# A two-layer graph attention kernel: three of four edges folded by TensorE in the first layer, two of them in one matmul per group, and the small logit operations moved into the next tile

## The chip, the cores and the metric

The kernel runs on one core of one Trainium2 chip. The metric is the time of one execution in microseconds on the device, the median of three runs. The engines are named as in the profile: PE is TensorE, DVE is VectorE, ACT is ScalarE, POOL is GpSimd and SP is SyncE, which issues plain transfers. Each engine has its own instruction stream and runs it in order; engines wait for each other on semaphores.

## The reference

A graph has 625 nodes with 768 features and 10000 edges. Two attention layers (8 heads in the first, 1 in the second) are computed, each of this form:

```python
fs = (x @ Ws + bs).reshape(-1, H, D)
fd = (x @ Wd + bd).reshape(-1, H, D)
e = jax.nn.leaky_relu(fs[src] + fd[dst], 0.2)
logits = jnp.einsum('ehd,hd->eh', e, attn)
m = jax.ops.segment_max(logits, dst, num_segments=N)
ex = jnp.exp(logits - m[dst])
denom = jax.ops.segment_sum(ex, dst, num_segments=N)
out = jax.ops.segment_sum((ex / denom[dst])[:, :, None] * fs[src], dst, num_segments=N)
```

An ELU, a residual and a layer norm follow. All data are 32-bit floats.

## The kernel before

The kernel sorts the edges into quads: up to four edges (G = 4) with the same destination share a row. There are 43 tiles (QT = 43) of 128 quads, so that a tile has 128 partitions and on each of them four edges j = 0 to 3. Both layers pass through a projection (PE), a loop over the 43 tiles, and a combination of the quads of one node. The change lies in the first layer's loop. Three tiles are in flight: the buffers `gring` (source rows, 4 edges of 776 numbers) and `fring` (destination rows) are rings of three slots, so tile t + 3 takes the slot of tile t.

What one tile k of the first layer costs each engine, in the order of its stream:

- POOL (`sources`, `destinations`, `weigh3`): it issues the gathers of the tile three ahead and weighs one edge. Its stream for tile k is: `destinations(k+3)` (one gather, line 491, waits for tile k's `dlt`), `weigh3(k)` (line 517, edge 3 times its attention weight, waits for ACT's exponential), a wait for the sums of tile k, two source gathers for edges 0 and 1 (line 486), a second such wait, and two source gathers for edges 2 and 3.
- DVE (`logits`): `pair` (line 893) adds source and destination rows for two edges into `z`; `relu_weigh` (line 941) applies the rectifier and the attention vector to the two in place; the other pair follows in the same way. Then the sums of the products over the 96 features of each head: for edges 2 and 3 by a reduction (line 907), for edges 0 and 1 by a short reduction (line 911) of what PE has folded. A small addition (line 915), the maximum over the four edges (line 918) and the difference `dlt` (line 921) end the tile.
- PE (`fold`, `add_edge`): `fold` multiplies pieces of `z` by the identity and accumulates six of them in one bank of PSUM, which shortens the sum over 96 features to 16 (lines 1248 to 1251). `add_edge` (line 1265) accumulates the weighted rows of an edge in PSUM in two halves of 388 columns.
- ACT (`weigh`, `save`): the exponential of `dlt` (line 572), then edges 0, 1 and 2 times their weights, eight instructions each (line 577), then the copy of the previous tile's sums out of PSUM (lines 592 and 593).

Every f32 matmul shows as two records in the trace (688 of `add_edge` for 344 matmuls in each layer). The waits that tie POOL to PE stand in POOL's loop:

```python
po.wait_ge(dlt_ready[l], t - (RING - 1))
destinations(l, t, u)
if l == 0:
    weigh3(t - RING)
po.wait_ge(sum_mm[l], (t - RING) * G + 2)
sources(l, t, u, 0)
po.wait_ge(sum_mm[l], (t - RING) * G + 4)
sources(l, t, u, 1)
```

`sum_mm` counts finished `add_edge` calls, four to a tile. Their order is `ORDER[0] = (0, 1, 3, 2)`, and PE's stream for tile k is edge 0 of k, the fold of tile k + 1, then edges 1, 3 and 2 of k.

Of the kernel before, what the change touches and what calls it, by code (L numbers as in the profile page):

```python
# [18 lines left out]
def gnn_kernel(nc, x, src, dst, W1s, b1s, W1d, b1d, attn1, ln1_w, ln1_b,  # L19
# [5 lines left out]
    P = 128  # L25
    N, D = x.shape
# [29 lines left out]
    with ctx:  # L56
# [18 lines left out]
        ident = sb("ident", [P, P])  # L75
        redu = sb("redu", [P, 2, H1])
        lgt = sb("lgt", [P, G, H1])
# [199 lines left out]
        fd_up = sem("fd_up")  # L277
        max_known = sem("max_known")
        folded = sem("folded")
        loop_step = [sem(f"loop_step{l}") for l in range(2)]  # L280
# [17 lines left out]
        heads = (H1, 1)  # L298
        PER = (6, 4)
        FOLD = 6  # L300
        ORDER = ((0, 1, 3, 2), (0, 1, 2, 3))
        params = ((W1s, b1s, W1d, b1d, attn1, ln1_w, ln1_b), (Wos, bos, Wod, bod, attno, lno_w, lno_b))
# [128 lines left out]
        def _(po):  # L431
# [88 lines left out]
            for l in range(2):  # L520

                first_gathers(l)
                for t in range(RING, QT):
                    u = t % RING
                    po.wait_ge(dlt_ready[l], t - (RING - 1))
                    destinations(l, t, u)
                    if l == 0:
                        weigh3(t - RING)
                    po.wait_ge(sum_mm[l], (t - RING) * G + 2)
                    sources(l, t, u, 0)  # L530
                    po.wait_ge(sum_mm[l], (t - RING) * G + 4)
                    sources(l, t, u, 1)
# [125 lines left out]
        def _(ve):  # L658
# [216 lines left out]
            def logits(l, t, u, trip, first=False):  # L875
# [20 lines left out]
                if l == 0:  # L896
                    if not first:
                        ve.wait_ge(folded, t)
                    a01 = pair(0, ROW)
                    need(a01)  # L900
                    relu_weigh(0).then_inc(z_ready, 1)
                    ve.wait_ge(rows_in_b[l][u], (trip + 1) * 32)
                    a23 = pair(1, ROW)
                    need(a23)
                    b23 = mark(relu_weigh(1))
                    need(b23)
                    r23 = mark(nc.vector.tensor_reduce(redu[:, :, :],  # L907
                                                       z[:, 2:4, 0:D].rearrange("p j (h d) -> p j h d", h=H),
                                                       axis=AX.X, op=ALU.add))
                    ve.wait_ge(folded, t + 1)  # L910
                    nc.vector.tensor_reduce(lgt[:, 0:2, :],  # L911
                                            ps[:, 6, 0:2 * D // FOLD].rearrange("p (j h n) -> p j h n", j=2, h=H),
                                            axis=AX.X, op=ALU.add).then_inc(fold_read, 1)
                    need(r23)
                    g23 = mark(tt(lgt[:, 2:4, :], redu[:, :, :], z[:, 2:4, D:ROW], ALU.add))  # L915
                    ve.wait_ge(fold_read, t + 1)
                    need(g23)
                    m = mark(nc.vector.tensor_reduce(maxima(l, t), lgt[:, :, :].rearrange("p g h -> p h g"),
                                                     axis=AX.X, op=ALU.max))
                    need(m)  # L920
                    tt(dlt[:, u, :, :], lgt[:, :, :], bc(maxima(l, t), 1, G), ALU.subtract).then_inc(dlt_ready[l], 1)
                else:
# [11 lines left out]
                    for j in range(2, G):  # L934
                        mark(dot(u, j))
                assert k[0] == per

            def relu_weigh(half):
# [185 lines left out]
            for l in range(2):  # L1124
# [9 lines left out]
                for t in range(LOOPS * RING, QT):  # L1134
                    logits(l, t, t % RING, t // RING)
                if l:
                    ve.wait_ge(loop_step[l], QT * PER[l])
# [16 lines left out]
        def _(te):  # L1154
# [84 lines left out]

            def fold(t, first=False):  # L1240

                te.wait_ge(z_ready, t + 1)
                if not first:
                    te.wait_ge(fold_read, t)
                for j in range(2):
                    parts = z[:, j, 0:D].rearrange("p (h f n) -> p f h n", h=H1, f=FOLD)
                    to = ps[:, 6, j * (D // FOLD):(j + 1) * (D // FOLD)].rearrange("p (h n) -> p h n", h=H1)
                    mm(to, ident[:, :], parts[:, 0, :, :], start=True, stop=False, skip_group_check=True)
                    mm(to[:, :, 0], ident[:, :], z[:, j, D:ROW], start=False, stop=False, skip_group_check=True)
                    for f in range(1, FOLD):  # L1250
                        last = mm(to, ident[:, :], parts[:, f, :, :], start=False, stop=(f == FOLD - 1),  # L1251
                                  skip_group_check=True)
                last.then_inc(folded, 1)
# [24 lines left out]
            def sums(l, t, u, first=False, above=None):  # L1278

                add_edge(l, t, u, 0, first)  # L1280
                if l == 0:
                    fold(t + 1)
                add_edge(l, t, u, 1)
                if above is not None:
# [27 lines left out]
            for l in range(2):  # L1312
# [10 lines left out]
                if l == 0:  # L1323
                    fold(0, True)
                else:
                    lift(0, 0, 0)
                    lift(1, 1, 0)
# [79 lines left out]
```

## Time and profile before

| | us |
|---|---|
| median of 3 runs | 1261.33 (1257.1 to 1261.66) |
| the profiled execution | 1258.79 |
| its span, from the first to the last instruction | 1257.1 |
| time outside the span | 1.7 |

The profile names instructions by engine, line and tile, with the busy time of each group. Busy shares of the whole span (PE 81%, DVE 79%, ACT 45%, POOL 54%) are means over stages with different limits: sorting and the first projection until about 140 us, the first layer's tiles until about 575 us, the combination until about 670 us, and the same again for the second layer. The figure PEclk is the clock that TensorE was granted, 1.00 being 2.4 GHz and 0.50 being 1.2 GHz.

### The profile page before, as it was taken

To read this page: it belongs to the slowest core of one execution; us is meant where nothing else is said; L and a number is where in the kernel's file an instruction comes from. 1 tells how busy PE (TensorE), PEld (TensorE's weight loads), DVE (VectorE), ACT (ScalarE), POOL (GpSimd) and SP (SyncE) were. 2 spreads that over 40 slices of the span, in tenths; PEclk is the share of its full clock that TensorE was granted. 3 is DMA by queue.
4 is the path that set the end of the run, shared out by engine and by line. 5 is a ranking of instruction groups with operands and counts; after the bars stand their busy time and mean duration, and the time that the engine had idled before them with its cause. 6 is when DMAs were issued, how large, how long until landed. Compare 5 with 4: busy or idle time off the path is not lost.

```text
span 1257.1 us, 14948 instructions
## 1 busy us (share of the span) xinstructions
PE 1023.3 (81%) x4289; PEld 670.6 (53%) x4290; DVE 989.2 (79%) x1456; ACT 561.0 (45%) x1525; POOL 673.7 (54%) x552
## 2 busy tenths in 40 slices
PE   3799388888888888886994995689998989979930
PEld 2565365555656655553884663344444444448830
DVE  5564699999999999997886733799999999972264
ACT  1000277777777777774004000356655566640030
POOL 1076578888888888880000002577777777710022
PEclk9699699999999999998897998699999999999975
DMA  7212667767767767652005013588888888840011
GB/s 252 96 54 59 208 169 202 200 194 200 200 190 197 199 200 199 196 175 75 1 0 200 26 64 127 184 262 262 264 262 254 271 267 263 264 136 5 0 38 49
DMA packets 46612, 203.04 MB, mean 162 GB/s; under 512 B 9142, under 2 KB 9768, under 8 KB 46328
## 3 DMA queue, kind: packets, MB, share of 16 engines
q0 software_dynamic: 35776, 170.96, 45.5%
q1 hardware_dynamic: 10808, 31.73, 7.0%
q8 instruction: 14, 0.23, 0.1%
q14 instruction: 14, 0.11, 0.0%
HBM read 190.43 MB, written 12.23 MB: 161 GB/s over the span
## 4 chain that ended last, share of the span: by engine, by line
PE 41%; DVE 29%; issue 17%; ACT 5%; DMA 5%; POOL 1%; DVEq 1%; SPq 0%; ACTq 0%; POOLq 0%
DVE z L893 12%; PE ps L1177 12%; PE ps L1306 11%; PE ps L1265 10%; DVE z L941 6%; PE ps L1275 5%; ACT gring L585 3%; DMA vres<-in_x_dram 2%; DVE lgt L911 1%; DMA gring<-fs_table,srcq 1%; DVE lgt L915 1%; PE ps L1309 1%; ACT dlt L581 1%; POOL gring L486 1%; DMA fd_table<-vres 1%
## 5 line engine op out<-in xcount | busy, mean ns | idle before, releaser
L486 POOL DMA_INDIRECT gring<-fs_table,srcq x344 | 430.9, 1253 | 333.0 <-DMA fs_table<-vres 192.8
L1265 PE MATMUL ps<-gring,ident 128*128 128x388 f32 x1376 | 501.6, 503 | 87.5 <-POOL gring L517 36.7
L1265 PEld LDWEIGHTS ps<-gring,ident 128*128 128x128 f32 x1376 | 249.7, 191 | 298.5 <-POOL gring L517 61.5
L577 ACT ACTIVATE gring<-gring 128x96 f32<-128x96 f32 x1032 | 278.7, 360 | 1.4
L893 DVE TENSOR_TENSOR z<-gring,ps 128x1540 f32<-128x1540 f32 x86 | 151.1, 1757 | 32.5 <-PE ps L1275 32.3
L893 DVE TENSOR_TENSOR z<-gring,fring 128x1552 f32<-128x1552 f32 x86 | 153.5, 1785 | 13.7 <-DMA fring<-fd_table,dstrow 10.1
L1177 PE MATMUL ps<-gring,vres 128*128 128x384 f32 x480 | 162.3, 499 | 2.4 <-ACT vres L564 2.0
L946 DVE SCALAR_TENSOR_TENSOR z<-z,a 128x770 f32<-128x770 f32 x172 | 158.5, 959 | 1.5
L941 DVE SCALAR_TENSOR_TENSOR z<-z,a 128x1536 f32<-128x1536 f32 x86 | 152.3, 1771 | 2.9
L1306 PE MATMUL ps<-vres,gring 128*128 x564 | 147.9, 403 | 4.0 <-DVE gring L1045 3.5
L585 ACT ACTIVATE gring<-gring,dlt 128x776 f32<-128x776 f32 x172 | 147.9, 930 | 1.4
L491 POOL DMA_INDIRECT fring<-fd_table,dstrow x86 | 110.2, 1281 | 38.8 <-issue 25.3
L1177 PEld LDWEIGHTS ps<-gring,vres 128*128 128x128 f32 x480 | 93.1, 196 | 66.6 <-issue 8.0
L1251 PE MATMUL ps<-z,ident 128*128 128x128 f32 x860 | 119.5, 287 | 0.0
L1306 PEld LDWEIGHTS ps<-vres,gring 128*128 128x128 f32 x564 | 103.2, 197 | 16.0 <-issue 5.3
L1251 PEld LDWEIGHTS ps<-z,ident 128*128 128x128 f32 x860 | 105.5, 196 | 0.0
L1275 PE MATMUL ps<-fring,ident 128*128 128x512 f32 (+1 forms) x172 | 66.1, 508 | 20.3 <-DMA fring<-fd_table,dstrow 12.8
L634 ACT ACTIVATE vres<-vres 128x768 f32<-128x768 f32 x10 | 8.3, 833 | 162.3 <-DVE vres L1061 162.3
L482 POOL DMA_INDIRECT srcq<-src_win,gmax x43 | 41.8, 972 | 71.2 <-DVE gmax L849 58.4
L907 DVE TENSOR_REDUCE redu<-z 128x16 f32<-128x1536 f32 x43 | 75.4, 1753 | 1.5
L517 POOL TENSOR_TENSOR gring<-gring 128x768 f32<-128x768 f32 x43 | 65.8, 1530 | 9.9 <-ACT gring L572 9.1
L581 ACT ACTIVATE dlt<-neglog,gmax 128x4 f32<-128x4 f32 x43 | 13.0, 301 | 128.7 <-DVE gmax L951 128.7
(212 smaller groups left out, 767.7 us busy)
## 6 DMA issues: line engine op xcount, KB each, us to landing
gring<-fs_table,srcq POOLq DMA_INDIRECT x344, 4.7
fs_table<-vres SPq DMA_DIRECT2D x10, 388.0 KB, 2.4
fd_table<-vres SPq DMA_DIRECT2D x10, 388.0 KB, 2.4
gring<-in_L_gnn_W1s_dram SPq DMA_DIRECT2D x1, 2304.0 KB, 9.4
gring<-in_L_gnn_W1d_dram SPq DMA_DIRECT2D x1, 2304.0 KB, 20.9
gring<-in_L_gnn_Wos_dram SPq DMA_DIRECT2D x1, 2304.0 KB, 11.3
gring<-in_L_gnn_Wod_dram SPq DMA_DIRECT2D x1, 2304.0 KB, 16.7
h_saved<-vres SPq DMA_DIRECT2D x1, 1920.0 KB, 8.7
```

Source lines behind the costliest of these rows:

```text
L486: po.indirect_dma_start(gring[:, u, j, :], None, fs_table[l], bass.IndirectOffsetOnAxis(ap=srcq[:, t, j:j + 1], axis=0))\
L491: po.indirect_dma_start(fring[:, u, :], None, fd_table[l], bass.IndirectOffsetOnAxis(ap=dstrow[:, t:t + 1], axis=0))\
L577: last = nc.scalar.activation(part, part, ACT.Copy, scale=gring[:, u, j, D + h:D + h + 1])
L585: nc.scalar.activation(gring[:, u, j, :], gring[:, u, j, :], ACT.Copy, scale=dlt[:, u, j, 0:1]).then_inc(prod_ready[l], 1)
L893: return mark(tt(z[:, two, 0:wide], gring[:, u, two, 0:wide], bc(fd, 1, 2), ALU.add))
L941: return nc.vector.scalar_tensor_tensor(two, two, 0.0, bc(a08[:, 0:D], 1, 2), ALU.max, ALU.mult)
L946: return nc.vector.scalar_tensor_tensor(row, row, 0.0, a08[:, :], ALU.max, ALU.mult, accum_out=neglog[:, u, j:j + 1])
L1177: last = mm(ps[:, b + hf, 0:D // 2], hT[:, k, c * P:(c + 1) * P], wts[:, m, k, hf * (D // 2):(hf + 1) * (D // 2)], start=(k == 0), stop=(k ...
L1251: last = mm(to, ident[:, :], parts[:, f, :, :], start=False, stop=(f == FOLD - 1), skip_group_check=True)
L1265: last = mm(ps[:, 2 * u + hf, 0:HALF], ident[:, :], gring[:, u, j, hf * HALF:(hf + 1) * HALF], start=(at == 0), stop=(at == G - 1), skip_g ...
L1275: last = mm(psf[:, 3072 + a:3072 + b], ident[:, :], fring[:, u, a:b], start=True, stop=True)
L1306: mm(psf[:, ds(C * D + k * third, third)], cb["hot"][:, u, :], row[:, k * third:(k + 1) * third], start=False, stop=False, skip_group_chec ...
```

## The change

In the first layer three edges are folded by PE instead of two, in two parts: `fold(t, 0)` takes edges 0 and 1 together, each matmul with 256 columns where there were two of 128; `fold(t, 1)` takes edge 2. DVE's reduction is left for edge 3 alone. The reduction of the folded part, the maximum and `dlt` of tile t - 1 move to tile t: the first two (`late_largest`) behind the first `pair`, the last (`late_difference`) behind the first `relu_weigh`. PE's order of edges becomes 0, 3, 1, 2 with `fold(t + 1, 0)` ahead of all four and `fold(t + 1, 1)` behind the second, and POOL's first wait counts three sums of the tile instead of two.

```diff
-        redu = sb("redu", [P, 2, H1])
+        redu = sb("redu", [P, 1, H1])
...
-        PER = (6, 4)
+        PER = (4, 4)
         FOLD = 6
-        ORDER = ((0, 1, 3, 2), (0, 1, 2, 3))
+        ORDER = ((0, 3, 1, 2), (0, 1, 2, 3))
...
-                    po.wait_ge(sum_mm[l], (t - RING) * G + 2)
+                    po.wait_ge(sum_mm[l], (t - RING) * G + (3, 2)[l])
                     sources(l, t, u, 0)
                     po.wait_ge(sum_mm[l], (t - RING) * G + 4)
...
                     if not first:
-                        ve.wait_ge(folded, t)
+                        ve.wait_ge(folded, 2 * t - 1)
                     a01 = pair(0, ROW)
+                    if not first:
+                        late_largest(t - 1)
                     need(a01)
                     relu_weigh(0).then_inc(z_ready, 1)
+                    if not first:
+                        late_difference(t - 1, (u - 1) % RING)
                     ve.wait_ge(rows_in_b[l][u], (trip + 1) * 32)
                     a23 = pair(1, ROW)
                     need(a23)
-                    b23 = mark(relu_weigh(1))
...
+                    relu_weigh(1).then_inc(z_ready, 1)
+                    ve.wait_ge(z_ready, 2 * t + 2)
+                    r3 = mark(nc.vector.reduce_sum(redu[:, 0, :], z[:, 3, 0:D].rearrange("p (h d) -> p h d", h=H),
+                                                   axis=AX.X))
+                    need(r3)
+                    mark(tt(lgt[:, 3, :], redu[:, 0, :], z[:, 3, D:ROW], ALU.add))
...
+            def late_largest(t):
+
+                ve.wait_ge(folded, 2 * t + 2)
+                nc.vector.tensor_reduce(lgt[:, 0:3, :],
+                                        ps[:, 6, 0:3 * D // FOLD].rearrange("p (j h n) -> p j h n", j=3, h=H1),
+                                        axis=AX.X, op=ALU.add).then_inc(fold_read, 1)
+                ve.wait_ge(fold_read, t + 1)
+                ve.wait_ge(loop_step[0], (t + 1) * PER[0])
+                nc.vector.tensor_reduce(maxima(0, t), lgt[:, :, :].rearrange("p g h -> p h g"),
+                                        axis=AX.X, op=ALU.max).then_inc(max_ready, 1)
+
+            def late_difference(t, u):
+
+                ve.wait_ge(max_ready, t + 1)
+                tt(dlt[:, u, :, :], lgt[:, :, :], bc(maxima(0, t), 1, G), ALU.subtract).then_inc(dlt_ready[0], 1)
...
+            def fold(t, half, first=False):
+
+                te.wait_ge(z_ready, 2 * t + half + 1)
+                if half == 0 and not first:
                     te.wait_ge(fold_read, t)
...
+                js = (slice(0, 2), slice(2, 3))[half]
+                n = js.stop - js.start
+                parts = z[:, js, 0:D].rearrange("p j (h f n) -> p f j h n", h=H1, f=FOLD)
...
             def sums(l, t, u, first=False, above=None):
 
+                if l == 0:
+                    fold(t + 1, 0)
                 add_edge(l, t, u, 0, first)
+                add_edge(l, t, u, 1)
                 if l == 0:
-                    fold(t + 1)
-                add_edge(l, t, u, 1)
+                    fold(t + 1, 1)
...
                 add_edge(l, t, u, 2)
                 add_edge(l, t, u, 3)
```

On PE, this is what stands in the second tile of the first layer before the change; `z` holds the products to be folded, `gring` the weighted rows, and `prod3_ready` is what POOL's `weigh3` signals:

```order
L1265 MATMUL ps<-gring,ident 128x388 [waits prod_ready0]
L1265 MATMUL ps<-gring,ident 128x388
L1248 MATMUL ps<-z,ident 128x128 [waits fold_read,z_ready]
L1249 MATMUL ps<-z,ident 128x8
L1251 MATMUL ps<-z,ident 128x128 x5
L1248 MATMUL ps<-z,ident 128x128
L1249 MATMUL ps<-z,ident 128x8
L1251 MATMUL ps<-z,ident 128x128 x5
L1265 MATMUL ps<-gring,ident 128x388 [waits prod_ready0]
L1265 MATMUL ps<-gring,ident 128x388
L1265 MATMUL ps<-gring,ident 128x388 [waits prod3_ready]
L1265 MATMUL ps<-gring,ident 128x388
```

Edge 2 follows these rows. The same tile on PE in the changed kernel begins so, and edge 2 follows again:

```order
L1263 MATMUL ps<-z,ident 128x256 [waits fold_read,z_ready]
L1264 MATMUL ps<-z,ident 128x16
L1266 MATMUL ps<-z,ident 128x256 x5
L1280 MATMUL ps<-gring,ident 128x388 [waits prod_ready0]
L1280 MATMUL ps<-gring,ident 128x388
L1280 MATMUL ps<-gring,ident 128x388 [waits prod3_ready]
L1280 MATMUL ps<-gring,ident 128x388
L1263 MATMUL ps<-z,ident 128x128 [waits z_ready]
L1264 MATMUL ps<-z,ident 128x8
L1266 MATMUL ps<-z,ident 128x128 x5
L1280 MATMUL ps<-gring,ident 128x388 [waits prod_ready0]
L1280 MATMUL ps<-gring,ident 128x388
```

The edge that waits for `weigh3` has moved from third to second place, and the fold of edge 2 now stands between it and edge 1.

On DVE, the second tile of the first layer before the change:

```order
L893 TENSOR_TENSOR z<-gring,fring 128x1552 [waits folded,rows_in_a0_1]
L941 SCALAR_TENSOR_TENSOR z<-z,a 128x2x768 [waits loop_step0]
L893 TENSOR_TENSOR z<-gring,fring 128x1552 [waits rows_in_b0_1]
L941 SCALAR_TENSOR_TENSOR z<-z,a 128x2x768 [waits loop_step0]
L907 TENSOR_REDUCE redu<-z 128x16 [waits loop_step0]
L911 TENSOR_REDUCE lgt<-ps 128x16 [waits folded]
L915 TENSOR_TENSOR lgt<-redu,z 128x16 [waits loop_step0]
L918 TENSOR_REDUCE gmax<-lgt 128x8 [waits loop_step0,fold_read]
L921 TENSOR_TENSOR dlt<-lgt,gmax 128x32 [waits loop_step0]
```

and in the changed kernel:

```order
L894 TENSOR_TENSOR z<-gring,fring 128x1552 [waits folded,rows_in_a0_1]
L935 TENSOR_REDUCE lgt<-ps 128x24 [waits folded]
L940 TENSOR_REDUCE gmax<-lgt 128x8 [waits loop_step0,fold_read]
L951 SCALAR_TENSOR_TENSOR z<-z,a 128x2x768 [waits loop_step0]
L946 TENSOR_TENSOR dlt<-lgt,gmax 128x32 [waits max_ready]
L894 TENSOR_TENSOR z<-gring,fring 128x1552 [waits rows_in_b0_1]
L951 SCALAR_TENSOR_TENSOR z<-z,a 128x2x768 [waits loop_step0]
L912 TENSOR_REDUCE redu<-z 128x8 [waits z_ready]
L915 TENSOR_TENSOR lgt<-redu,z 128x8 [waits loop_step0]
```

Rows L935, L940 and L946 belong to the tile before; the reduction of PSUM gives 24 numbers instead of 16, the one of `z` 8 instead of 16. POOL's stream is the same row for row, but for the number of sums that its first wait counts.

## Rows read from the trace of the kernel before

**Rows 1.** Busy time per engine in one stretch: PE, PEld, DVE, ACT, POOL, PEclk, DMA.
```profile
300.00:350.00 50.00, 44.40 (x220) 29.93 (x220) 48.32 (x46) 37.33 (x135) 43.02 (x31) 1.00 0.71 199
```

**Rows 2.** Timeline of POOL: weigh3 of tile 1, one later cycle, weigh3 of tile 39 (start, length).
```profile
168.69 1.49 POOL L517 TENSOR_TENSOR gring<-gring 128x768 f32<-128x768 f32 x1
...
410.21 1.49 POOL L517 TENSOR_TENSOR gring<-gring 128x768 f32<-128x768 f32 x1
413.15 2.05 POOL L486 DMA_INDIRECT gring<-fs_table,srcq  x1 [0.31 <-issue]
...
550.60 1.48 POOL L517 TENSOR_TENSOR gring<-gring 128x768 f32<-128x768 f32 x1
```

**Rows 3.** Timeline of DVE: head and tail of one tile, and the next tile's first instruction.
```profile
412.61 1.77 DVE L893 TENSOR_TENSOR z<-gring,fring 128x1552 f32<-128x1552 f32 x1 [0.29 <-issue]
...
419.69 1.75 DVE L907 TENSOR_REDUCE redu<-z 128x16 f32<-128x1536 f32 x1
421.36 0.41 DVE L911 TENSOR_REDUCE lgt<-ps 128x16 f32<-128x256 f32 x1
421.69 0.32 DVE L915 TENSOR_TENSOR lgt<-redu,z 128x16 f32<-128x16 f32 x1
422.15 0.21 DVE L918 TENSOR_REDUCE gmax<-lgt 128x32 f32 x1
...
422.50 1.77 DVE L893 TENSOR_TENSOR z<-gring,fring 128x1552 f32<-128x1552 f32 x1
```

**Rows 4.** Timeline of PE and ACT in the same tile (records of matmuls; x8 is two edges).
```profile
411.75 2.87 PE L1265 MATMUL ps<-gring,ident 128*128 128x388 f32 x8 [0.74 <-POOL gring L517]
412.61 6.48 ACT L577 ACTIVATE gring<-gring 128x96 f32<-128x96 f32 x24
414.90 1.57 PE L1265 MATMUL ps<-gring,ident 128*128 128x388 f32 x4 [0.27 <-ACT gring L577]
416.31 0.41 PE L1248 MATMUL ps<-z,ident 128*128 128x128 f32 x2
417.89 0.39 PE L1248 MATMUL ps<-z,ident 128*128 128x128 f32 x2
419.46 1.47 PE L1265 MATMUL ps<-gring,ident 128*128 128x388 f32 x4
```

**Rows 5.** Groups by line, 168 to 562 us: busy, mean ns | idle before, releaser.
```profile
L486 POOL DMA_INDIRECT gring<-fs_table,srcq x156 | 221.9, 1422 | 43.9 <-issue 43.9
L517 POOL TENSOR_TENSOR gring<-gring 128x768 f32<-128x768 f32 x40 | 59.2, 1481 | 0.7
L491 POOL DMA_INDIRECT fring<-fd_table,dstrow x39 | 57.0, 1461 | 11.9 <-issue 11.9
```

**Rows 6.** Timeline in the second layer: gathers beside an addition that reads PSUM.
```profile
882.12 2.77 PE L1265 MATMUL ps<-gring,ident 128*128 128x388 f32 x8
882.25 0.94 POOL L486 DMA_INDIRECT gring<-fs_table,srcq  x1 [0.30 <-issue]
882.32 1.76 DVE L893 TENSOR_TENSOR z<-gring,ps 128x1540 f32<-128x1540 f32 x1 [0.29 <-PE ps L1275]
...
885.16 1.61 POOL L486 DMA_INDIRECT gring<-fs_table,srcq  x1 [0.72 <-PE ps L1265]
```

**Rows 7.** Timeline of PE, combination: six records of 256 columns, then two of 8.
```profile
604.85 1.54 PE L1306 MATMUL ps<-vres,gring 128*128 x6
606.23 0.28 PE L1309 MATMUL ps<-vres,gring 128*128 x2
606.37 1.54 PE L1306 MATMUL ps<-vres,gring 128*128 x6
```

**Rows 8.** Timeline of PE at the start of the first layer's tiles.
```profile
151.59 2.96 PE L1265 MATMUL ps<-gring,ident 128*128 128x388 f32 x4 [5.02 <-ACT gring L577]
...
158.41 4.08 PE L1265 MATMUL ps<-gring,ident 128*128 128x388 f32 x12
```

**Rows 9.** Busy time per engine around that point, columns as in the first group.
```profile
148.00:149.00 1.00, 0.00 (x0) 0.00 (x0) 1.00 (x1) 1.00 (x1) 0.69 (x2) 1.00 0.97 267
150.00:151.00 1.00, 0.00 (x0) 0.00 (x0) 1.00 (x1) 1.00 (x5) 0.97 (x2) 0.50 0.93 317
156.00:157.00 1.00, 1.00 (x10) 1.00 (x9) 1.00 (x1) 0.00 (x0) 0.00 (x0) 0.84 0.00 0
```

More of the change, by code:

```diff
@@ L278, in gnn_kernel @@
         max_known = sem("max_known")
+        max_ready = sem("max_ready")
         folded = sem("folded")
@@ L904, in logits @@
                     need(a23)
-                    b23 = mark(relu_weigh(1))
[L906 to L921, printed above, removed]
+                    relu_weigh(1).then_inc(z_ready, 1)
[4 more added lines that the diff above has]
+                    mark(tt(lgt[:, 3, :], redu[:, 0, :], z[:, 3, D:ROW], ALU.add))
                 else:
@@ L1135, in _ @@
                     logits(l, t, t % RING, t // RING)
-                if l:
+                if l == 0:
+                    late_largest(QT - 1)
+                    late_difference(QT - 1, (QT - 1) % RING)
+                else:
                     ve.wait_ge(loop_step[l], QT * PER[l])
@@ L1238, in _ @@
             transposes(0, 2)
-            def fold(t, first=False):
-                te.wait_ge(z_ready, t + 1)
-                if not first:
+            def fold(t, half, first=False):
+                te.wait_ge(z_ready, 2 * t + half + 1)
+                if half == 0 and not first:
                     te.wait_ge(fold_read, t)
[L1245 to L1252, printed above, removed]
+                js = (slice(0, 2), slice(2, 3))[half]
+                n = js.stop - js.start
+                parts = z[:, js, 0:D].rearrange("p j (h f n) -> p f j h n", h=H1, f=FOLD)
+                to = ps[:, 6, js.start * (D // FOLD):js.stop * (D // FOLD)]
+                to = to.rearrange("p (j h n) -> p j h n", j=n, h=H1)
+                mm(to, ident[:, :], parts[:, 0, :, :, :], start=True, stop=False, skip_group_check=True)
+                mm(to[:, :, :, 0], ident[:, :], z[:, js, D:ROW], start=False, stop=False, skip_group_check=True)
+                for f in range(1, FOLD):
+                    last = mm(to, ident[:, :], parts[:, f, :, :, :], start=False, stop=(f == FOLD - 1),
+                              skip_group_check=True)
                 last.then_inc(folded, 1)
@@ L1278, in sums @@
             def sums(l, t, u, first=False, above=None):
+                if l == 0:
+                    fold(t + 1, 0)
                 add_edge(l, t, u, 0, first)
+                add_edge(l, t, u, 1)
                 if l == 0:
-                    fold(t + 1)
-                add_edge(l, t, u, 1)
+                    fold(t + 1, 1)
                 if above is not None:
@@ L1323, in _ @@
                 if l == 0:
-                    fold(0, True)
+                    fold(0, 0, True)
+                    fold(0, 1)
                 else:
```

## The prediction

> **What bounds the kernel now.** I first read the busy time by stretch. In the middle of the first layer [rows 1] DVE is busy 48.3 of 50 us and PE 44.4, at a granted clock of 1.00, the 2.4 GHz level. POOL shows 43.0, which looks like slack. The timeline of POOL takes that back: from one `weigh3` to the next it waits for no other engine. Its gaps are put down to "issue" (0.28 us a source gather, 43.9/156; 0.30 a destination gather, 11.9/39 [rows 5]), and gaps and work fill the cycle: 4 x (1.422 + 0.28) + (1.461 + 0.305) + 1.481 = 10.06 us. The cycle itself, from tile 1 to tile 39, is (550.60 - 168.69) / 38 = 10.05 us [rows 2]. DVE's tile is as long (412.61 to 422.50 is 9.89 us, to which the loop's turn every third tile adds [rows 3]). So two engines are full at once, and PE follows.
>
> They are full together because the one holds up the other. The gather issued at 413.15 takes 2.05 us and ends at 415.20, 0.82 us after DVE's `pair` (412.61 to 414.38) [rows 2, 3]. Beside an addition with one input in PSUM a gather takes 0.94 us [rows 6]. I read this as: POOL's gather can't pass while DVE runs an operation with both inputs in SBUF, and ends some 0.8 us behind it. The mean gather of the first layer, 1.422 us, is therefore 0.94 us of own work and the rest DVE's doing.
>
> **What the change removes from DVE and adds to PE.** The reduction of `z` halves: 1.75 us to about 0.88 (estimate: time by elements). The reduction of PSUM reads 384 numbers instead of 256. From 0.41 us for 256 and 1.75 for 1536 [rows 3] an element costs 1.05 ns, so it takes about 0.55. DVE's tile becomes 10.05 - 0.87 + 0.14 = 9.32 us. The moved maximum, difference and addition keep their length; behind a long operation their mutual waits vanish, worth at most 0.2 us (0.46 us from the addition's start to the maximum's, where the addition lasts 0.32). That bounds DVE between 9.1 and 9.3 us.
>
> On PE the cost goes by columns. Before, one edge's fold is 14 records and takes 417.89 - 416.31 = 1.58 us, two take 3.15 [rows 4], so 0.11 us a record. For 256 columns: six such records and two of 8 columns repeat every 1.52 us [rows 7]; less 2 x 0.11 this is 0.217 each. The two-edge fold then has 12 x 0.217 + 2 x 0.11 = 2.82 us: one matmul for two edges saves only 0.33. The third edge adds 1.58. PE's tile is 4 x 1.41 for the edges (414.90 to 416.31) + 2.82 + 1.58 = 10.04 us at most, without waits.
>
> **What the change moves: a ring through POOL and PE.** This is the term that decides. Before, POOL's first source gathers waited for edges 0 and 1, which don't need `weigh3`. They went out 0.16 us behind it, while PE did edges 3 and 2. Now three sums are counted, and PE's stream puts `weigh3`'s edge 3 and the new fold ahead of the third. So for every tile k, in order:
>
> - `weigh3(k)`: 1.48 us [rows 5];
> - PE starts edge 3 within 0.06 us (410.21 + 1.49 = 411.70 to 411.75 [rows 2, 4]): 1.41 us to the fold behind it;
> - fold of edge 2 of tile k + 1: 1.58 us;
> - edge 1: 1.57 us to its end [rows 4];
> - from PE's end to POOL's start 0.27 us (882.12 + 2.77 = 884.89 to 885.16 [rows 6]);
> - four source gathers with three gaps: 4 x 1.422 + 0.84 = 6.53 us;
> - the next destination gather with its gap, 1.77 us; then `weigh3(k + 1)`.
>
> No step can overtake another: POOL is in order, its wait needs edge 1, edge 1 stands behind edge 3, and edge 3 needs `weigh3`. POOL's own 9.78 us get 4.89 us of PE added: **14.67 us a tile** instead of 10.05. The second wait (four sums) is hidden: edge 2 ends 1.4 us behind edge 1, under the two gathers.
>
> The other moved waits cost nothing, since the ring covers them. Count from the end of edge 1 of tile k. The short fold ended 1.57 us earlier; DVE's reduction, maximum and first `relu_weigh` (0.55 + 0.3 + 1.76) bring the difference at about +1.3 us, which POOL's destination gather wants at +6.8. ACT has edge 0 weighed at about +3.8 (8 of 24 instructions in 6.48 us are 2.16 [rows 4]). DVE then does 4.9 us more and the next `pair`, and stands at the short fold's wait from about +8 to +13: some 5 us idle a tile. If that cover went, DVE's 9.3 us would be the limit.
>
> **The clock.** PE's idle time gathers in one place. After edge 1 come edge 2 (to +1.4), the two-edge fold (to +4.2) and edge 0 (to +5.7); then PE waits for `weigh3`, which ends at 0.27 + 9.78 = +10.05: 4.4 us idle in each tile. The trace has such a stretch: idle for 5.02 us up to 151.59 [rows 8], with 1.00 granted from 1.4 to 2.4 us into it and 0.50, that is 1.2 GHz, from 3.4 us on; it was full again after 156 [rows 9]. The edge and fold behind it took 158.41 - 151.59 = 6.82 us [rows 8], against 419.46 - 414.90 = 4.56 at the full clock [rows 4]: 2.26 us lost, on the very path of the ring. The bounds are 0 (the clock holds) and 4.56 us (all three steps at twice their time). I take 2.26, since 4.4 us lies beyond the 3.4 at which the clock had fallen. The tile is then 14.67 + 2.26 = **16.93 us**.
>
> **The sum.** The ring turns from `weigh3` of tile 0 to that of tile 39, 39 times; behind it no gathers are left, and start and tail I leave as they are. 39 x (16.93 - 10.05) = 268 us on the profiled execution's 1258.8 give **1527 us**. The median of the runs lies 2.5 us above that execution, which is nothing beside this.
>
> **A rule weighed.** Which price a gather has is open: 0.94 us beside nothing, 1.42 on average now, 2.05 at most in these rows. DVE will idle a third of the time, which speaks for less; but when POOL issues, DVE is in just those long operations, since both start from the same fold. I take 1.422. The Trainium skill (SBUF — State Buffer, "Who interferes with whom") says that `tensor_tensor` with both inputs in SBUF contends with GpSimd's reads, but was not seen to stall GpSimd's descriptor generation. By its second half gathers would cost 0.94 us throughout and the sum would be that of the third rival below. The trace differs from that half: 2.05 us beside the one `pair`, 0.94 beside the other. The measurement decides.
>
> **The rivals.**
>
> 1. *The clock holds.* If PE's idle stretch is shorter than worked out, or broken up, the tile is 14.67 us: 39 x 4.62 = 180, **1439 us**. For it speaks that 4.4 us is only 1 us beyond the fall, and that a quicker POOL shortens it.
> 2. *The clock never recovers.* Short of work, PE stays at 1.2 GHz: 14.67 + 4.56 = 19.2 us a tile, **1616 us**. Against it: some 9 us of dense matmuls a tile, and a recovery within 5 us in the trace.
> 3. *Gathers pass freely.* 5 x 0.94, with 3 x 0.28 + 0.305 of gaps, 1.48 and 4.89 make 12.2 us; PE's idle stretch shrinks to some 2 us and the clock holds. 39 x 2.17 = 85, **1343 us**.
> 4. *The other side: DVE sets the pace.* At 9.2 us a tile it gains 0.85 x 39 = 33: **1226 us**. It decides only if the ring falls below 9.2 us. With 4.89 us of PE and `weigh3` in it, the five gathers and their gaps would have 2.8 us, 0.57 each; the least in these rows is 0.94 alone. What remains is that I misread the ring's order.
> 5. *The change does nothing: PE sets the pace* at its 10.04 us, as full as DVE was. **1259 us**. It needs the same short ring.
>
> **How the numbers follow.** The forecast (ring with falling clock) has 0.50, the clock that holds 0.28, free gathers 0.08, the clock that stays low 0.05, a ring stretched otherwise 0.04, DVE's pace 0.03, no change 0.02. Gathers moved by 0.15 us each, up or down, shift the forecast by 0.75 x 39 = 29 us, and the clock's price from 2.26 to 2.7 adds 17; so its own range is 1490 to 1575. The range given holds it and the clock that holds with the same 29 us below: 1410 to 1575, leaving the free gathers and the extremes out, a little over 2 in 10 with the tails. A measurement of this kernel can tell about 0.5%, 6 us, from no change: faster 0.03, same 0.02, slower 0.95.
>
> **What would show it.** POOL's gap before the first source gather of a tile, now 0.16 us and put down to issue, should be 4.5 us or more and put down to PE's `add_edge`, 40 times. `weigh3` should follow itself every 14.7 to 17 us. DVE should stand some 5 us a tile at the reduction of PSUM, behind the fold. PE should wait some 4 to 5 us a tile for `weigh3`, with a granted clock well under 1.00 in 300 to 350 us if the forecast holds, and 1.00 if the first rival does. The two-edge fold should take 2.8 us at the full clock. The second layer should be unchanged. I am wrong if POOL's waits for `add_edge` in the first layer stay near zero, or if the tile stays near 10 us with them.

## The result and the profile after

| | us |
|---|---|
| before, median of 4 runs | 1260.57 (1257.1 to 1261.66) |
| after, median of 4 runs | 1542.13 (1538.18 to 1544.41) |
| ratio, with its 95% interval | 1.2236 (1.22 to 1.2272) |
| the profiled execution after, and its span | 1544.41, 1542.7 |

The changed kernel is 22% slower. The time is lost in the first layer: from its first `pair` to its last takes 712.5 us instead of 430.4, while the same stretch of the second layer takes 325.4 us against 326.1.

Three of the longest waits of the changed kernel, over the whole span (engine and line, what it waited for, total us, times, longest; 40 of the 78 in the first row, with 265 us, fall in the first layer):

```profile
POOL gring L487 <- PE ps L1280: 299.7, 78, 7.8
DVE lgt L935 <- PE ps L1266: 271.6, 42, 8.4
PE ps L1280 <- POOL gring L518: 203.1, 40, 5.6
```

POOL's source gathers wait for PE's edges, PE's edges wait for POOL's `weigh3`, and DVE waits for PE's fold. Two engines that wait for each other in every tile are a ring. The busy time by stretch (PE, PEld, DVE, ACT, POOL, PEclk, DMA) answers to [rows 1] in its first row and to [rows 9] in the others:

```profile
300.00:350.00 50.00, 33.62 (x127) 22.40 (x126) 25.93 (x26) 22.39 (x81) 28.74 (x18) 0.90 0.40 119
412.00:413.00 1.00, 0.00 (x0) 0.00 (x0) 0.17 (x1) 0.14 (x1) 0.99 (x1) 1.00 0.51 211
414.00:415.00 1.00, 0.46 (x1) 0.46 (x2) 0.00 (x0) 0.00 (x0) 0.49 (x1) 0.50 0.67 255
421.00:422.00 1.00, 1.00 (x4) 0.59 (x4) 0.77 (x3) 0.00 (x0) 0.00 (x0) 1.00 0.00 0
```

No engine is full any more: PE is busy 33.6 of 50 us, DVE 25.9, POOL 28.7. The clock shows 1.00 while PE stands idle, 0.50 (1.2 GHz) where it takes up work again at 414.5, and 1.00 once more from 421.

The groups by line from 200 to 820 us (busy, mean ns | idle before, releaser) answer to [rows 5] in the first three rows:

```profile
L487 POOL DMA_INDIRECT gring<-fs_table,srcq x144 | 210.9, 1464 | 270.7 <-PE ps L1280 237.8 <-issue 32.9
L518 POOL TENSOR_TENSOR gring<-gring 128x768 f32<-128x768 f32 x36 | 64.6, 1795 | 0.6
L492 POOL DMA_INDIRECT fring<-fd_table,dstrow x36 | 64.0, 1779 | 11.0 <-issue 11.0
L912 DVE TENSOR_REDUCE redu<-z 128x8 f32<-128x768 f32 x36 | 34.3, 953 | 1.2
L935 DVE TENSOR_REDUCE lgt<-ps 128x24 f32<-128x384 f32 x36 | 20.1, 558 | 246.5 <-PE ps L1266 246.5
L894 DVE TENSOR_TENSOR z<-gring,fring 128x1552 f32<-128x1552 f32 x72 | 129.7, 1802 | 41.4 <-DMA gring<-fs_table,srcq 41.4
```

These rows give a tile's account. POOL waits 237.8 / 36 = 6.6 us for PE. Its own part is 4 x 1.464 + 32.9 / 36 + 11.0 / 36 + 1.779 + 1.795 = 10.65 us. The sum, 17.25 us, is what passes from `weigh3` to `weigh3`: tile 1 has it at 171.53, tile 39 at 827.77, 17.27 us apart on average.

One turn of the ring on the timeline (start, length; the engines mixed in order of time, short rows and ACT's left out):

```profile
402.76 1.76 DVE L951 SCALAR_TENSOR_TENSOR z<-z,a 128x1536 f32<-128x1536 f32 x1
403.38 1.99 POOL L487 DMA_INDIRECT gring<-fs_table,srcq  x1 [6.26 <-PE ps L1280]
404.53 1.77 DVE L894 TENSOR_TENSOR z<-gring,fring 128x1552 f32<-128x1552 f32 x1
404.57 0.70 PE L1263 MATMUL ps<-z,ident 128*128 128x256 f32 x2 [0.15 <-DVE z L951]
405.68 1.45 POOL L487 DMA_INDIRECT gring<-fs_table,srcq  x1 [0.30 <-issue]
406.33 1.76 DVE L951 SCALAR_TENSOR_TENSOR z<-z,a 128x1536 f32<-128x1536 f32 x1
407.43 1.49 POOL L487 DMA_INDIRECT gring<-fs_table,srcq  x1 [0.30 <-issue]
407.49 1.47 PE L1280 MATMUL ps<-gring,ident 128*128 128x388 f32 x4
409.22 0.95 POOL L487 DMA_INDIRECT gring<-fs_table,srcq  x1 [0.30 <-issue]
410.40 1.77 DVE L894 TENSOR_TENSOR z<-gring,fring 128x1552 f32<-128x1552 f32 x1 [1.12 <-DMA gring<-fs_table,srcq]
410.47 2.52 POOL L492 DMA_INDIRECT fring<-fd_table,dstrow  x1 [0.30 <-issue]
413.01 1.48 POOL L518 TENSOR_TENSOR gring<-gring 128x768 f32<-128x768 f32 x1
414.54 2.95 PE L1280 MATMUL ps<-gring,ident 128*128 128x388 f32 x4 [5.59 <-POOL gring L518]
```

PE has nothing from 408.96 until `weigh3` ends, and then edge 3 takes 2.95 us instead of the 1.57 that an edge has in [rows 4]. The `pair` at 410.40 waited for rows to land, and the destination gather beside it ends 0.82 us after it.

### The profile page after: what moved, and what is told of

It is laid out like the page before. It is cut to its first block, busy times and chain, and to the rows that moved or that the text cites. A ratio compares the mean times of both kernels' runs of the same rounds, so it can differ in the third digit from the quotient of the medians.

```text
span 1542.7 us, 14919 instructions
## 1 busy us (share of the span) xinstructions
PE 1150.8 (75%) x4289; PEld 757.9 (49%) x4290; DVE 955.5 (62%) x1456; ACT 560.9 (36%) x1525; POOL 704.1 (46%) x552
## 4 chain that ended last, share of the span: by engine, by line
PE 51%; POOL 25%; issue 9%; DVE 6%; ACT 4%; DMA 4%; DVEq 0%; SPq 0%; ACTq 0%; POOLq 0%
PE ps L1280 19%; POOL gring L487 16%; PE ps L1190 10%; PE ps L1323 9%; POOL gring L518 5%; PE ps L1266 5%; POOL fring L492 4%; PE ps L1290 4%; ACT gring L586 2%; DMA vres<-in_x_dram 2%; PE ps L1263 1%; DVE z L894 1%; ACT dlt L582 1%; PE ps L1326 1%; DMA fd_table<-vres 1%
## 5 line engine op out<-in xcount | busy, mean ns | idle before, releaser
L1280 PE MATMUL ps<-gring,ident 128*128 128x388 f32 x1376 | 546.2, 539 | 237.5 <-POOL gring L518 203.1
L487 POOL DMA_INDIRECT gring<-fs_table,srcq x344 | 437.2, 1271 | 582.8 <-PE ps L1280 299.7
L1280 PEld LDWEIGHTS ps<-gring,ident 128*128 128x128 f32 x1376 | 270.6, 205 | 437.2 <-POOL gring L518 228.0
L935 DVE TENSOR_REDUCE lgt<-ps 128x24 f32<-128x384 f32 x43 | 24.0, 558 | 271.6 <-PE ps L1266 271.6
L1266 PE MATMUL ps<-z,ident 128*128 128x256 f32 (+1 forms) x860 | 177.1, 358 | 0.0
L573 ACT ACTIVATE gring<-dlt 128x32 f32<-128x32 f32 x43 | 9.9, 229 | 391.5 <-DVE dlt L946 391.5
L1266 PEld LDWEIGHTS ps<-z,ident 128*128 128x128 f32 x860 | 144.4, 213 | 9.9
L492 POOL DMA_INDIRECT fring<-fd_table,dstrow x86 | 120.6, 1403 | 41.4 <-issue 25.0
L518 POOL TENSOR_TENSOR gring<-gring 128x768 f32<-128x768 f32 x43 | 79.3, 1845 | 12.4 <-ACT gring L573 11.7
L1263 PEld LDWEIGHTS ps<-z,ident 128*128 128x128 f32 x172 | 41.1, 259 | 76.6 <-issue 41.7
L1263 PE MATMUL ps<-z,ident 128*128 128x256 f32 (+1 forms) x172 | 56.8, 422 | 25.3 <-DVE z L951 25.3
```

Source lines behind the costliest of these rows:

```text
L487: po.indirect_dma_start(gring[:, u, j, :], None, fs_table[l], bass.IndirectOffsetOnAxis(ap=srcq[:, t, j:j + 1], axis=0))\
L492: po.indirect_dma_start(fring[:, u, :], None, fd_table[l], bass.IndirectOffsetOnAxis(ap=dstrow[:, t:t + 1], axis=0))\
L518: nc.gpsimd.tensor_tensor(row, row, bc(gring[:, t % RING, G - 1, D:D + H1], 2, D // H1), ALU.mult)\
L1266: last = mm(to, ident[:, :], parts[:, f, :, :, :], start=False, stop=(f == FOLD - 1), skip_group_check=True)
L1280: last = mm(ps[:, 2 * u + hf, 0:HALF], ident[:, :], gring[:, u, j, hf * HALF:(hf + 1) * HALF], start=(at == 0), stop=(at == G - 1), skip_g ...
```

## The experiments

The ratios are to the kernel before, timed beside them on the same chip (its medians there lie between 1257.1 and 1258.8); kernels without one have a single run with a profile. "The tile" is the mean from `weigh3` of tile 1 to that of tile 39: 10.05 us before, 17.27 after.

**Ring taken away.** The changed kernel, with the old order of edges and the old wait:

```diff
-        ORDER = ((0, 3, 1, 2), (0, 1, 2, 3))
+        ORDER = ((0, 1, 3, 2), (0, 1, 2, 3))
...
-                    po.wait_ge(sum_mm[l], (t - RING) * G + (3, 2)[l])
+                    po.wait_ge(sum_mm[l], (t - RING) * G + 2)
```

> The changed kernel, but the edges are summed in the old order 0, 1, 3, 2 and POOL's first wait counts two sums again; the three-edge fold in two parts and the moved small operations stay. Theory (the ring weigh3, edge 3, short fold, edge 1, gathers makes the time): without it a tile is the longest of POOL's 10.06 us, PE's 10.04 at most and DVE's 9.3, so 10.0 to 10.3 us and 1258 to 1270 us in all, granted clock 1.00 in the first layer, POOL's waits for the sums near zero. Rival (the third folded edge on PE or the later dlt costs it): stays above 1400 us.

Measured: 1288.61 us (1287.37 to 1290.91), ratio 1.0244 (1.0224 to 1.0265); the tile 10.88 us, the clock 1.00 from 300 to 450 us. So 254 of the 282 us come from the place of edge 3 and the wait behind it. But 31 us stay that I had not expected. On the timeline of this kernel a tile of 10.65 us is laid out so:

```profile
409.32 0.56 DVE L935 TENSOR_REDUCE lgt<-ps 128x24 f32<-128x384 f32 x1 [1.47 <-PE ps L1266]
409.33 0.99 POOL L487 DMA_INDIRECT gring<-fs_table,srcq  x1
410.24 1.75 DVE L951 SCALAR_TENSOR_TENSOR z<-z,a 128x1536 f32<-128x1536 f32 x1
412.13 0.23 ACT L573 ACTIVATE gring<-dlt 128x32 f32<-128x32 f32 x1 [3.15 <-DVE dlt L946]
416.71 1.79 DVE L894 TENSOR_TENSOR z<-gring,fring 128x1552 f32<-128x1552 f32 x1
416.80 1.57 PE L1280 MATMUL ps<-gring,ident 128*128 128x388 f32 x4 [0.37 <-ACT gring L578]
417.66 2.17 POOL L518 TENSOR_TENSOR gring<-gring 128x768 f32<-128x768 f32 x1
419.97 0.56 DVE L935 TENSOR_REDUCE lgt<-ps 128x24 f32<-128x384 f32 x1 [1.47 <-PE ps L1266]
419.98 0.98 POOL L487 DMA_INDIRECT gring<-fs_table,srcq  x1 [0.15 <-issue]
```

Two chains are equally long (rows between them are left out). One is a new, smaller ring: `late_largest` at 409.32, `relu_weigh`, `dlt`, the exponential at 412.13, ACT's weighing of two edges, edge 1 at 416.80, the short fold behind it, and `late_largest` again at 419.97. The other is POOL, without one wait for another engine: `weigh3` now meets the `pair` of 416.71 and takes 2.17 us, where it took 1.48 [rows 2].

**Ring alone.** The kernel before, with the new order of edges and the new wait, the same two lines the other way round:

```diff
-        ORDER = ((0, 1, 3, 2), (0, 1, 2, 3))
+        ORDER = ((0, 3, 1, 2), (0, 1, 2, 3))
...
-                    po.wait_ge(sum_mm[l], (t - RING) * G + 2)
+                    po.wait_ge(sum_mm[l], (t - RING) * G + (3, 2)[l])
```

> The kernel before, with nothing changed but the order of edges (0, 3, 1, 2) and POOL's first wait, which counts three sums. Two-edge fold, reduction of two edges and small operations stay as before. Theory (ring): weigh3 1.48, edge 3 1.41, edge 1 1.57, 0.33 of hand-over, gathers 8.30 make 13.1 us a tile, so 1258.8 + 39 x 3.04 = 1377 us with the clock at 1.00; PE is idle about 4 us a tile, and if its clock falls there, up to 2.3 us more a tile, 1465 us. Rival (fold and late dlt cost it): about 1260 us.

Measured: 1364.48 us, 107 above before; the tile 12.76 us, the clock 0.90. POOL's groups by line from 200 to 640 us:

```profile
L486 POOL DMA_INDIRECT gring<-fs_table,srcq x140 | 163.3, 1167 | 184.9 <-PE ps L1265 152.9 <-issue 32.0
L517 POOL TENSOR_TENSOR gring<-gring 128x768 f32<-128x768 f32 x34 | 50.3, 1480 | 0.6
L491 POOL DMA_INDIRECT fring<-fd_table,dstrow x34 | 32.1, 946 | 10.3 <-issue 10.3
```

The two lines alone make the ring: POOL waits 152.9 / 34 = 4.5 us a tile for PE. Its own part sinks to 8.3 us, as gathers that wait fall beside less of DVE's work (1.167 and 0.946 us instead of 1.422 and 1.461), so the time came out below what I expected at a full clock.

**Fold behind.** The changed kernel, with `fold(t + 1, 1)` behind the third edge in PE's order, out of the ring:

```diff
                 add_edge(l, t, u, 1)
-                if l == 0:
-                    fold(t + 1, 1)
...
                 add_edge(l, t, u, 2)
+                if l == 0:
+                    fold(t + 1, 1)
                 add_edge(l, t, u, 3)
```

> The changed kernel with one move on PE: the short fold stands behind edge 1 (third in order) instead of ahead of it. Theory (ring): the fold's 1.58 us at the full clock, 2.5 to 3.1 at half the clock, leave the ring; 17.27 us a tile become 14.2 to 15.7, so 1422 to 1480 us. Rival (DVE's wait for the short fold sets the tile, not POOL's): the fold and with it dlt come later, and the time rises above 1542 us.

Measured: 1386.0 us, the tile 13.19. POOL's timeline over one tile:

```profile
284.48 1.48 POOL L518 TENSOR_TENSOR gring<-gring 128x768 f32<-128x768 f32 x1
289.17 0.98 POOL L487 DMA_INDIRECT gring<-fs_table,srcq  x1 [3.20 <-PE ps L1280]
...
297.59 1.48 POOL L518 TENSOR_TENSOR gring<-gring 128x768 f32<-128x768 f32 x1
```

The wait is 3.20 us, against 4.89 - 1.58 = 3.31 by the prediction's terms, and the turn 13.11 against 14.67 - 1.58 = 13.09. The clock was 1.00 up to 400 us, with PE idle about 1.5 us ahead of edge 3; I had kept some of its price, so the time came out below the 1422 to 1480 us that I expected.

**PE kept busy.** The changed kernel, with 14 matmuls of 128 columns per tile behind edge 0, into a bank of PSUM that nobody reads; they fill PE's idle time and are no part of the result:

```diff
                 add_edge(l, t, u, 0, first)
+                if l == 0:
+                    for n in range(14):
+                        mm(ps[:, 7, 0:P], ident[:, :], ident[:, :], start=True, stop=True)
                 add_edge(l, t, u, 1)
```

> The changed kernel with 14 more matmuls of 128 columns per tile on PE behind edge 0, into a bank of PSUM that nothing reads; they fill about 3.1 us of the 5 us in which PE waits for weigh3. Theory (the clock falls in that idle stretch and costs the ring 1.7 to 2.3 us a tile): granted clock near 1.00 from 300 to 350 us, the tile falls from 17.27 to 15.0 to 15.6 us, the whole to 1453 to 1477 us, though PE does more. Rival (the clock costs the ring nothing, since something else ends later): 1542 us or more.

Measured: 1487.26 us, 55 less than the changed kernel, though PE does 3.3 us more per tile; the tile 15.78 us. PE's timeline in a tile at the full clock:

```profile
214.19 3.29 PE L1300 MATMUL ps<-ident 128*128 128x128 f32 x28
219.17 1.57 PE L1280 MATMUL ps<-gring,ident 128*128 128x388 f32 x4 [1.69 <-POOL gring L518]
```

Idle for 1.69 us instead of 5.59, PE takes 1.57 us for edge 3 instead of 2.95, and POOL waits 4.76 us behind `weigh3` instead of 6.6. This held in 28 of the 38 turns from `weigh3` of tile 1 to that of tile 39, which take 15.58 us on average. In the other ten the clock fell all the same and a turn took 16.36, which is most of the 10 us above what I expected; PE had been idle for 2.1 to 2.5 us in them, as in some of the turns that held. The clock theory stands: work that nobody needs made the kernel faster.

**Moved operations alone.** The kernel before, with only PSUM's reduction, the maximum and `dlt` moved into the next tile (`late_largest`, `late_difference`, for two folded edges):

```diff
                     a01 = pair(0, ROW)
+                    if not first:
+                        late_largest(t - 1)
                     need(a01)
                     relu_weigh(0).then_inc(z_ready, 1)
+                    if not first:
+                        late_difference(t - 1, (u - 1) % RING)
...
```

> The kernel before with one part of the change alone: reduction of the folded part, maximum and dlt of tile t - 1 run in tile t, as in the change; two edges folded by two-times-six matmuls, PE's order and POOL's waits stay as before. Theory: later dlt costs nothing as long as POOL lags behind the exponential (7.5 us before the change); the ring through the moved operations (dlt, exponential 0.46, edge 0 weighed 2.16, edge 0 summed 1.41, fold 3.15, reduction and maximum 0.8, relu_weigh 1.7) is about 9.7 us, below POOL's 10.06: 1250 to 1266 us. Rival (the late dlt itself costs, as the 10.65 us tile of the kernel without POOL's ring suggests): 1275 us or more.

Measured: 1378.41 us (1377.26 to 1379.5), ratio 1.0954 (1.094 to 1.0968); the tile 12.95 us. I had expected no more than 1266. The chain that ended last (start, length), from 410 us, its short pieces left out:

```profile
410.13 0.19 DVE dlt L947
410.61 2.24 ACT gring L578 x8
412.90 1.90 PE ps L1279 x4
415.45 2.22 PE ps L1265 x10
418.02 1.23 PE ps L1265 x10
419.27 1.78 DVE z L894
```

Another ring. `dlt` now comes after the first `pair` of the next tile, that `pair` may overwrite `z` only when PE has folded it, and on PE the fold stands behind edge 0 of the tile before, which needs that tile's `dlt`. It turns once in 13.28 us in this stretch, at a clock of 0.90.

**Fold ahead.** The same with the two-edge fold in one matmul per group and ahead of edge 0, as the change has it (only the move is shown):

```diff
-                add_edge(l, t, u, 0, first)
                 if l == 0:
                     fold(t + 1)
+                add_edge(l, t, u, 0, first)
```

> As the kernel with the moved operations alone, but the two-edge fold stands ahead of the first edge on PE and its two edges go in one matmul, as in the change; POOL's order and waits as before. Theory: the 13.28 us tile of the moved operations alone was a ring through the fold behind edge 0 and the next pair's wait for it (dlt, exponential 0.48, edge 0 weighed 2.24, summed 1.9, fold 4.5 at a low clock, pair 1.77, reduction and maximum 0.8, relu_weigh 1.67). With the fold ahead of edge 0 that ring is cut, the moved operations cost nothing, and POOL's 10.06 to 10.7 us set the tile: 1252 to 1285 us, granted clock 1.00. Rival (the late dlt costs by itself, wherever the fold stands): 1330 us or more.

Measured: 1301.47 us (1300.17 to 1304.09), ratio 1.0351 (1.0333 to 1.0369). That takes 77 us off, so the ring of the last experiment was through the fold's place. But it is 16 us above the 1285 that I had expected at most, and the clock is not full (0.95 from 300 to 350 us). What stays is mostly POOL (chain from 399 to 422 us, shares by line):

```profile
by line: POOL gring L487 42.4%; PE ps L1278 19.9%; POOL gring L518 16.0%; POOL fring L492 14.6%; issue 10.0%
```

**Short fold early.** The kernel without the ring (the first experiment), with `fold(t + 1, 1)` also ahead of edge 1, which cuts its smaller ring:

```diff
-                add_edge(l, t, u, 1)
                 if l == 0:
                     fold(t + 1, 1)
+                add_edge(l, t, u, 1)
```

> The kernel without POOL's ring (old order of edges, first wait of two) and with the short fold moved ahead of the second edge on PE. Theory: its 10.65 us tile was a second ring, from dlt over the exponential (0.46), two weighed edges (4.33), the second edge's sum (1.41), the short fold (1.76), reduction and maximum (0.9) and relu_weigh (1.7) to the next dlt; with the fold one edge earlier this ring is about 8.4 us, and POOL's 10.06 us set the tile: 1250 to 1265 us. Rival (POOL, whose weigh3 now meets the pair and takes 2.17 us, set the 10.65): stays at 1280 to 1290 us.

Measured: 1300.6 us (1296.51 to 1305.89), ratio 1.0342 (1.0321 to 1.0363). It gains nothing: it is 12 us above the kernel without the ring, where I had expected 1265 at most. The chain from 399 to 422 us holds POOL and nothing else:

```profile
by line: POOL gring L487 53.9%; POOL fring L492 21.4%; POOL gring L518 16.9%; issue 12.0%
```

So the rest of the loss lies in POOL's stream, which waits for nobody and still takes longer. From 200 to 550 us a source gather takes 1.555 us, a destination gather 1.784 and `weigh3` 1.803, against 1.421, 1.473 and 1.481 before: 4 x 0.134 + 0.311 + 0.322 = 1.17 us, and the tile grew from 10.05 to 11.15. They are longer where they meet DVE: in this stretch the destination gathers take 2.43 and 2.50 us and one `weigh3` takes 2.42.

**Half of `weigh3` on ACT.** The last kernel, with four of the eight heads of edge 3 weighed by ACT, and the edges in the order 0, 1, 2, 3 (the edits of the order and of PE's wait are left out):

```diff
-                row = gring[:, t % RING, G - 1, 0:D].rearrange("p (h d) -> p h d", h=H1)
+                row = gring[:, t % RING, G - 1, D // 2:D].rearrange("p (h d) -> p h d", h=H1 // 2)
...
+                    for h in range(H1 // 2):
+                        part = gring[:, u, G - 1, h * (D // H1):(h + 1) * (D // H1)]
+                        last = nc.scalar.activation(part, part, ACT.Copy, scale=gring[:, u, G - 1, D + h:D + h + 1])
+                    last.then_inc(prod3_half, 1)
```

> As the one before, and half of weigh3 (four heads of edge 3) on ACT, which has room, the edges summed in order 0, 1, 2, 3. Theory: POOL's own cycle falls by 0.75 us to 9.3 or a little more, ACT's rises from 7.6 to 8.7, PE's 9.6 to 10.0 us set the tile: 1240 to 1258 us, at or slightly below the kernel before. Rival (gathers fill whatever DVE leaves, so POOL's cycle does not shrink with weigh3): within 0.5% of the one before it.

Measured: 1261.35 us (median of 12, 1254.2 to 1267.01), ratio 1.0015 (0.9999 to 1.0031). This gives back the 39 us, but no more. I put it down to the relief of POOL; the order of the edges changed with it and was not tried alone. From 300 to 350 us PE is full, and the chain from 399 to 422 us holds nothing but PE:

```profile
300.00:350.00 50.00, 48.49 (x218) 34.27 (x217) 44.96 (x46) 42.17 (x155) 42.89 (x30) 1.00 0.63 190
by line: PE ps L1286 49.6%; PE ps L1271 40.0%; PE ps L1268 9.9%; PE ps L1269 2.7%; issue 0.1%
```

PE is busy for 9.90 us of a tile of 10.20 here, so with the third folded edge on PE there is next to nothing to win over the 10.05 us of before.

**Fold apart.** The kernel with the short fold early, but edges 0 and 1 folded by separate matmuls:

```diff
-                parts = z[:, js, 0:D].rearrange("p j (h f n) -> p f j h n", h=H1, f=FOLD)
...
+                for j in ((0, 1), (2,))[half]:
+                    parts = z[:, j, 0:D].rearrange("p (h f n) -> p f h n", h=H1, f=FOLD)
```

> As the one with the early short fold, but edges 0 and 1 folded by separate matmuls of 128 columns as before the change, 42 records a tile instead of 28. Theory (cost goes by columns): PE gains 0.33 us a tile, which matters only if PE sets the tile: within 0 to +13 us of its twin. Rival (a matmul costs by its number, so that two edges in one save half): 1.6 us more on PE a tile, PE above 11 us, +40 us or more.

Measured: 1297.1 us (1294.5 to 1300.87), ratio 1.0301 (1.0286 to 1.0316), against 1300.6 with one matmul for both. Joining the two edges saves nothing that shows where POOL sets the pace.

**Fold ahead, half of `weigh3` on ACT.** Two folded edges, the fold ahead, and ACT's help as above (no edit shown):

> As the one before, and half of weigh3 (four heads of edge 3) on ACT, edges summed in order 0, 1, 2, 3. Theory: POOL falls below 10 us, DVE with its two-edge reduction takes 9.9 to 10.05 us a tile, PE 8.5: 1245 to 1262 us. Rival (POOL's gathers and half weigh3 meet DVE's long operations and fill the tile again): 1270 us or more.

Measured: 1273.45 us (1272.31 to 1275.61), ratio 1.012 (1.0102 to 1.0137). Its chain from 399 to 422 us is led by ACT's weighing (26.8%), the landing of source rows (20.7%) and POOL's gathers (21.1%). That is above the 1245 to 1262 us that I expected; which of the three costs it was not tried further.

None of these kernels is measurably faster than the kernel before.

## Why the prediction held, step by step

**The mechanism** was the ring of `weigh3`, edge 3, short fold, edge 1 and the gathers. Taking it away gives 254 us back, and making it alone, without the short fold in it, costs 107. At the full clock POOL's wait is 4.76 us with the short fold in the ring and 3.20 without it, 1.56 apart; the fold was put at 1.58. Its terms against the runs, per tile:

| | predicted | measured |
|---|---|---|
| PE's links at the full clock | 4.89 | 4.76 (kernel kept busy) |
| price of the clock | 2.26 | 6.6 - 4.76 = 1.84 |
| POOL's own part | 9.78 | 10.65 |
| the tile | 16.93 | 17.25 |

With 39 turns, 39 x (17.27 - 10.05) = 282 us on 1258.8 give 1540; the profiled execution took 1544.4. The forecast of 1527 was 15 us low, and three terms were mis-sized. Their errors partly cancel, by luck: over 39 turns POOL's part alone adds 34 us, the clock takes off 16 and PE's links 5.

**POOL's part** was 0.87 us too small. The source gathers were nearly right (1.464 against 1.422 us). The destination gather (1.779 against 1.461) and `weigh3` (1.795 against 1.481) were not: one or the other now meets the first `pair` of the next tile. In the turn shown, that `pair` starts 4.72 us after the source gather of 405.68 was issued, as it waits for its rows (1.15 us a tile, 41.4 / 36). The prediction had let DVE go from the tile's tail straight into that `pair`, and left the landing out.

**The clock** fell as forecast, at 39 of 39 turns, behind 5.1 us of idle PE (203.1 / 40; 4.4 forecast). Its price was 0.42 us too high, because in many turns it was full again before the short fold's end: in the turn that ends at 403.38, it is full from 400.2 us, the fold ends at 401.8 and POOL waits 6.26 us; in the one at 422.24, it is full only from 420.7, the fold ends at 420.5 and POOL waits 7.75 us. The rival in which it holds came true only where the idle time was filled (the kernel kept busy) or shortened (the fold behind).

**What else was named.** POOL's gap before the first source gather (4.5 us or more forecast) is 6.6, and it comes 40 times; `weigh3` follows itself every 17.27 us (14.7 to 17 forecast), between 15.6 and 18.8; the granted clock from 300 to 350 us is 0.90 ("well under 1.00" was forecast); DVE's wait at PSUM's reduction (some 5) is 6.8, 246.5 / 36; the two-edge fold (2.82) lasts from 404.57 to 407.49, 2.92; the reductions (0.88 and 0.55) take 0.953 and 0.558. The second layer is as before.

**The rule weighed.** The Trainium skill (SBUF — State Buffer, "Who interferes with whom") says that `tensor_tensor` was not seen to stall descriptor generation. The turn shown differs again: the gathers issued at 403.38, 405.68, 407.43 and 410.47 end 0.85, 0.83, 0.83 and 0.82 us after an operation of DVE with two inputs in SBUF (the second and fourth after a `pair`, which is a `tensor_tensor`), and the one of 409.22, with only the end of an addition of 8 numbers beside it, takes 0.95. But the prediction's reading, that a gather can't pass while DVE runs such an operation, is too wide: the first two end while the next one, begun at once (404.53 and 406.33), still runs at its usual length. In the kernel before, 151 of the 190 gathers from `weigh3` of tile 1 to that of tile 39 start inside such an operation, and every one ends 0.81 to 0.83 us behind its end, 76 of them with the next already running; the other 39 take 0.95 to 0.99 us. So it seems to be an early step of the gather that waits, not all of it.

**The step that failed** is one that the sum didn't need: "The other moved waits cost nothing, since the ring covers them ... If that cover went, DVE's 9.3 us would be the limit." The cover's half is right, but not the rest. Without the ring the tile is 10.88 us, not 9.3, and the moved operations alone cost 120 us with PE's old order and 44 us with the fold ahead. Nor could DVE be the limit at 9.3 us while the prediction itself put PE at up to 10.04: with POOL relieved, PE was the engine that filled the tile (9.90 us busy of 10.20). The later `dlt` closes new rings through the place of the folds, and the pairs then fall on `weigh3` and the gathers. The fourth rival, DVE setting the pace at 1226 us, had no ground here.

## What to carry to other kernels

Before a wait is counted one step later, write down what stands ahead of that step on its engine, back to the waiting engine itself: if it comes back there, every link is added to each turn, and the idle time it makes can cost clock as well. When a result is moved to a later place, look for who needs it on other engines and what stands behind them, and price which long operations it puts side by side. A cost that is "covered" by a larger one has to be measured with the cover taken away before it is called nothing. And add up every engine's tile after the change: work taken from a full engine gains only as far as the engine that receives it has room.

## What the runs showed of the hardware

**POOL and DVE hold each other up.** `weigh3` takes 1.48 us alone and 2.17 when it starts inside a `pair` (the kernel without the ring, 417.66), and it works the other way too. In the kernel with the fold behind, an addition of 8 numbers on DVE, which takes 0.17 us elsewhere, takes 1.33 us and ends 0.02 us after `weigh3`:

```profile
402.37 1.48 POOL L518 TENSOR_TENSOR gring<-gring 128x768 f32<-128x768 f32 x1
402.54 1.33 DVE L915 TENSOR_TENSOR lgt<-redu,z 128x8 f32<-128x8 f32 x1
```

The same section of the Trainium skill says that a DVE instruction with two SBUF inputs contends with a GpSimd instruction that reads SBUF; here the trace agrees.

**The clock can fall in every pass of a loop.** In the changed kernel it did so at each of the 39 turns, as an idle stretch of 4.0 to 5.6 us came back in each, and edge 3 took between 2.08 and 2.96 us instead of 1.57. The Trainium skill (TensorE: Matmul & The Clock Gate, "HAM oscillation — how this bites in real kernels") tells of a loop in which every pass waits and starts slow; the trace agrees.
